# Perceiver block on one core: order of loads, weight splits and query products at the head, partial output sums in the last head pair, one expert slot loaded in the down groups

## What was changed

At the head, the weight of the queries is loaded in two halves directly behind the first two token blocks, and ScalarE and VectorE split each half between the token blocks; the statistics of the second token half come behind them. The first query groups are interleaved otherwise with the transposes of the second token half, the first query group of that half comes ahead of the first absorb products, and the third score block comes behind the first transposed probabilities. The low half of the value weight goes from VectorE to GpSimd. In the self attention, the last token block is transposed between the first two projections; in the last pair, the low half of the first output block goes from VectorE to GpSimd and its output products of seven head pairs are spread over the pair, in a PSUM bank of their own. In the mixture, the raw shared weights lie in the region of the third slot, the gate weight of that slot is loaded as soon as they are split, ahead of the outputs, the others in another order, and the second shared down product comes ahead of the transposes of the picks.

```diff
@@ -207,11 +208,11 @@
+                for n in range(2):
+                    half = slice(n * KD // 2, (n + 1) * KD // 2)
+                    sp.dma_start(wq_raw[:, half, :], wq[n * D // 2:(n + 1) * D // 2].rearrange("(k p) n -> p k n", p=P)).then_inc(wq_in[n], 16)
                 sp.dma_start(ident[:, :], ident_dram).then_inc(const_in, 16)
-                for g in range(2, GH):
-                    sp.dma_start(x[:, g, :], x_dram[g * P:(g + 1) * P, :]).then_inc(x_in[g], 16)
-                sp.dma_start(wq_raw[:, :, :], wq.rearrange("(k p) n -> p k n", p=P)).then_inc(w_in[0], 16)
-                for g in range(GH, G):
+                for g in range(2, G):
@@ -222,15 +223,15 @@
-                sp.wait_ge(w_lo, 2)
-                sp.dma_start(wo_raw[:, :, :], wo.rearrange("(k p) n -> p k n", p=P)).then_inc(w_in[2], 16)
+                load_ctxT(0, 2)
...
-                load_ctxT(0, 2)
+                sp.wait_ge(w_lo, 1)
+                sp.dma_start(wo_raw[:, :, :], wo.rearrange("(k p) n -> p k n", p=P)).then_inc(w_in[2], 16)
...
+                            pe.wait_ge(wq_lo, k // 2 + 1)
...
@@ -398,7 +401,9 @@
-                    if not first:
+                    if first:
+                        scores(g, 2)
+                    else:
@@ -438,22 +443,25 @@
+                queries(0, 0)
+                turn_tokens(GH)
+                queries(0, 1)
+                turn_tokens(GH + 1)
+                turn_tokens(GH + 2)
+                queries(0, 2)
+                turn_tokens(GH + 3)
+                queries(0, 3)
+                queries(1, 0)
                 pe.wait_ge(w_lo, 1)
-                for m in range(XP):
-                    queries(0, m)
-                    turn_tokens(GH + m)
-                pe.wait_ge(w_lo, 2)
...
-                queries(1, 0)
+                queries(1, 1)
                 absorb(0, 2)
-                queries(1, 1)
+                queries(1, 2)
...
-                queries(1, 2)
+                queries(1, 3)
                 scores(0, 1)
-                queries(1, 3)
-                scores(0, 2)
@@ -529,8 +537,6 @@
-                    if first:
-                        split_weights(3, wvh, wv_raw)
...
@@ -545,6 +551,8 @@
+                        if first:
+                            split_weights(3, wvh, wv_raw)
@@ -581,33 +589,41 @@
-                split_weights(0, wqh, wq_raw)
-                for g in range(GH):
-                    split_tokens(g)
+                for n in range(2):
+                    act.wait_ge(wq_in[n], 16)
+                    half = slice(n * KD // 2, (n + 1) * KD // 2)
+                    act.activation(wqh[:, half, :], wq_raw[:, half, :], ACT.Copy).then_inc(wq_hi, 1)
+                    for g in range(n * 2, n * 2 + 2):
+                        split_tokens(g)
+                split_ctxT(0, 0)
                 roots(1)
+                act.wait_ge(last_in, 16)
+                act.activation(lasth[:, :], last_raw[:, :], ACT.Copy).then_inc(last_hi, 1)
+                copy_queries(0)
+                split_tokens(GH)
                 split_weights(1, wkh, wk_raw)
-                split_ctxT(0, 0)
-                for m in range(XP):
-                    copy_queries(m)
-                    split_tokens(GH + m)
+                copy_queries(1)
+                split_tokens(GH + 1)
+                split_tokens(GH + 2)
+                copy_queries(2)
+                split_tokens(GH + 3)
+                copy_queries(3)
...
+                copy_queries(XP)
...
-                copy_queries(XP)
+                copy_queries(XP + 1)
...
-                act.wait_ge(last_in, 16)
-                act.activation(lasth[:, :], last_raw[:, :], ACT.Copy).then_inc(last_hi, 1)
-                copy_queries(XP + 1)
                 split_ctx(0, 0)
+                copy_queries(XP + 2)
...
-                copy_queries(XP + 2)
+                copy_queries(XP + 3)
@@ -794,35 +808,43 @@
+                def split_query_weights(n):
+                    dve.wait_ge(wq_hi, n + 1)
+                    half = slice(n * KD // 2, (n + 1) * KD // 2)
+                    dve.tensor_tensor(wql[:, half, :], wq_raw[:, half, :], wqh[:, half, :].bitcast(F32), ALU.subtract).then_inc(wq_lo, 1)
+
...
-                for g in range(2, GH):
-                    split_tokens(g - 2)
-                    center(g)
-                split_weights(0, wqh, wql, wq_raw)
-                for g in range(GH - 2, GH):
-                    split_tokens(g)
+                split_tokens(0)
+                center(2)
+                split_tokens(1)
+                center(3)
+                split_query_weights(0)
+                split_tokens(2)
+                split_tokens(3)
+                split_query_weights(1)
...
+                dve.wait_ge(last_hi, 1)
+                dve.tensor_tensor(lastl[:, :], last_raw[:, :], lasth[:, :].bitcast(F32), ALU.subtract).then_inc(last_lo, 1)
+                split_tokens(GH)
                 split_weights(1, wkh, wkl, wk_raw)
-                for g in range(GH + 2, G):
-                    split_tokens(g - 2)
-                    center(g)
-                for g in range(G - 2, G):
-                    split_tokens(g)
+                center(GH + 2)
+                split_tokens(GH + 1)
+                center(GH + 3)
+                split_tokens(GH + 2)
+                split_tokens(GH + 3)
...
-                dve.wait_ge(last_hi, 1)
-                dve.tensor_tensor(lastl[:, :], last_raw[:, :], lasth[:, :].bitcast(F32), ALU.subtract).then_inc(last_lo, 1)
...
+                def group(g, first, last):
...
+                    if first:
+                        pool.wait_ge(w_hi, 3)
+                        pool.tensor_tensor(wvl[:, :, :], wv_raw[:, :, :], wvh[:, :, :].bitcast(F32), ALU.subtract).then_inc(wv_lo, 1)
@@ -963,6 +992,11 @@
+                def project(g, ks):
+                    for k in ks:
+                        mm = products(pe, ps[:, sum_bank(g), :], (aoh[g % 2][:, k, :], aol[g % 2][:, k, :]), (woh[:, k, :], wol[:, k, :]), k == 0, k == NP - 1)
+                    return mm
+
...
@@ -991,12 +1025,17 @@
+                    if last:
+                        pe.wait_ge(part_lo, 1)
+                        project(0, (0, 1, 2))
...
+                    if last:
+                        project(0, (3, 4))
@@ -1007,32 +1046,25 @@
-                        elif s:
-                            pe.wait_ge(ao_odd, p)
                         for g in range(G):
-                            mm = products(pe, ps[0:DH, (4, 6)[s] + g // 4, g % 4 * P:(g % 4 + 1) * P],
+                            mm = products(pe, ps[0:DH, ((2, 4) if last else (4, 6))[s] + g // 4, g % 4 * P:(g % 4 + 1) * P],
...
-                projected(0, 1, 0)
...
+                pe.wait_ge(wo_lo, NP - 1)
                 pair(NP - 1, True)
-                pe.wait_ge(wo_lo, NP)
-
...
-                        mm = products(pe, ps[:, g % 2, :], (aoh[g % 2][:, k, :], aol[g % 2][:, k, :]), (woh[:, k, :], wol[:, k, :]), k == 0, k == NP - 1)
-                    return mm
...
@@ -1043,8 +1075,8 @@
-                pe.wait_ge(part_lo, 1)
-                project(0, range(NP - 1))
+                project(0, (5, 6))
+                pe.wait_ge(wo_lo, NP)
...
-                    copy_values(p, 0)
-                    act.wait_ge(shifted, p + 1)
-                    act.activation(prob[:, :, :, :], prob[:, :, :, :], ACT.Exp).then_inc(exp_done, 1)
-                    copy_values(p, 1)
...
+                    copy_values(p, 0)
+                    act.wait_ge(shifted, p + 1)
+                    act.activation(prob[:, :, :, :], prob[:, :, :, :], ACT.Exp).then_inc(exp_done, 1)
+                    copy_values(p, 1)
...
-                split_projected(0, 0, 0)
-                split_projected(0, 1, 0)
...
+                split_projected(0, 0, 0)
...
+                split_projected(0, 1, 0)
...
-                    if last:
-                        dve.wait_ge(part_hi, 1)
-                        dve.tensor_tensor(aol[0][:, 0:NP - 1, :], ao[:, 0:NP - 1, 0:P], aoh[0][:, 0:NP - 1, :].bitcast(F32), ALU.subtract).then_inc(part_lo, 1)
...
-                    dve.tensor_copy(ao[0:DH, at, :].rearrange("p a n -> p (a n)"), ps[0:DH, 4:6, :].rearrange("p a n -> p (a n)")).then_inc(ao_even, 1)
+                    dve.tensor_copy(ao[0:DH, at, :].rearrange("p a n -> p (a n)"), ps[0:DH, 2 if last else 4:4 if last else 6, :].rearrange("p a n -> p (a n)")).then_inc(ao_even, 1)
...
-                split_projected(0, 1, 0, 1)
+                split_projected(0, 0, 0, 0)
...
+                split_projected(0, 1, 0, 1)
@@ -1289,6 +1318,8 @@
+                pool.wait_ge(part_hi, 1)
+                pool.tensor_tensor(aol[0][:, 0:NP - 1, :], ao[:, 0:NP - 1, 0:P], aoh[0][:, 0:NP - 1, :].bitcast(F32), ALU.subtract).then_inc(part_lo, 1)
@@ -1318,10 +1349,11 @@
+    s_raw = early("c_s_raw", [P, 2, KD, P], F32)
+    sd_raw = early("c_sd_raw", [P, D], F32)
```

(55 more changed lines are left out.)

## The program it belongs to

```python
def _L0_xattn_ref(x, context, mask, W_q, W_k, W_v, W_o, b_o):      # 8 heads of 64
    q = (x @ W_q).reshape(b, n, HEADS, DIM_HEAD)
    k = (context @ W_k).reshape(b, j, HEADS, DIM_HEAD)
    v = (context @ W_v).reshape(b, j, HEADS, DIM_HEAD)
    sim = jnp.einsum('bihd,bjhd->bhij', q, k) * scale
    sim = jnp.where(mask[:, None, None, :], sim, max_neg)
    attn = jax.nn.softmax(sim, axis=-1)
    out = jnp.einsum('bhij,bjhd->bihd', attn, v).reshape(b, n, INNER)
    return out @ W_o + b_o

def _L0_attn_ref(hidden_states, wq, wk, wv, wo, rel_bias):         # 16 heads of 64
    ...
    scores = jnp.einsum('bhqd,bhkd->bhqk', q, k) + position_bias
    attn = jax.nn.softmax(scores, axis=-1)
    out = jnp.einsum('bhqk,bhkd->bhqd', attn, v)
    return out.transpose(0, 2, 1, 3).reshape(b, s, INNER) @ wo

def _L0_ffn_ref(hidden_states, gate_w, Wg, Wu, Wd, Sg, Su, Sd):    # E = 16, T = 1024, C = 128, I = 2048, IS = 1024
    scores = jax.nn.softmax(flat_x @ gate_w.T, axis=-1).T
    topk_weight, topk_idx = jax.lax.top_k(scores, C)
    xg = flat_x[topk_idx]
    h = jax.nn.gelu(jnp.einsum('ecd,eid->eci', xg, Wg), approximate=False) * jnp.einsum('ecd,eid->eci', xg, Wu)
    eo = jnp.einsum('eci,edi->ecd', h, Wd) * topk_weight[..., None]
    flat_out = jnp.zeros_like(flat_x).at[topk_idx.reshape(-1)].add(eo.reshape(-1, d))
    shared = jax.nn.gelu(hidden_states @ Sg.T, approximate=False) * (hidden_states @ Su.T) @ Sd.T
    return flat_out.reshape(b, s, d) + shared

x = x + _L0_xattn_ref(_layernorm(x), ctx_768, mask_BxS2_bk0, ...)
x = x + _L0_attn_ref(_layernorm(x), ...)
x = x + _L0_ffn_ref(_layernorm(x), ...)
```

## Baseline

| | before |
|---|---|
| runs | 1363.76, 1362.53, 1357.47 us |
| median | 1362.53 us |
| the profiled execution | 1357.25 us |
| its span | 1355.5 us |
| PE / weight loads / DVE / ACT / POOL busy | 95% / 81% / 76% / 55% / 24% |
| granted TensorE clock, mean | 0.98 |

### One profiled run, no edit

The page is one execution under the profiler, slowest core; times in us unless marked ns, Lnnn a source line. Parts: engine busy times, 40 slices in busy tenths (PEclk is TensorE's granted clock), DMA queues, the critical chain, the costliest instruction groups (busy, mean ns, idle before and its releaser), DMA issues.

```text
span 1355.5 us, 21687 instructions
## 1 busy us (share of the span) xinstructions
PE 1287.1 (95%) x7914; PEld 1091.5 (81%) x7914; DVE 1026.8 (76%) x1395; ACT 751.9 (55%) x943; POOL 321.4 (24%) x205
## 2 busy tenths in 40 slices
PE   5889999998799999898999999999999999999996
PEld 4789999998588888785787878888888888888885
DVE  6467777776456556564898489999999999999994
ACT  3465565556233443432323277777777777777772
POOL 0244444441021121101231002222222222111212
PEclk9899999999889999998999999999999999999999
DMA  6233233331011111003520199999999999999971
GB/s 236 75 109 92 87 87 89 92 94 33 24 40 54 31 39 39 25 25 115 211 70 24 57 416 412 407 357 377 377 366 361 376 386 370 371 371 359 381 281 20
DMA packets 77054, 262.10 MB, mean 193 GB/s; under 512 B 6808, under 2 KB 40504, under 8 KB 52312
## 3 DMA queue, kind: packets, MB, share of 16 engines
q1 hardware_dynamic: 73432, 253.19, 50.4%
q0 software_dynamic: 3584, 8.39, 2.7%
HBM read 252.98 MB, written 8.59 MB: 193 GB/s over the span
## 4 chain that ended last, share of the span: by engine, by line
PE 50%; DVE 2%; issue 1%; DMA 1%; ACT 0%; POOLq 0%; SPq 0%; POOL 0%; DVEq 0%; ACTq 0%
PE ps L43 16%; PE ps L45 16%; PE ps L44 16%; PE ps L1519 2%; PE ps L1504 1%; DMA c_slots<-in_wu 1%; DVE c_best_at L1718 0%; DVE c_score L1724 0%; DVE c_slots_lo L1769 0%; DVE c_best L1720 0%; DVE c_hsl L1736 0%; DVE c_htl L1764 0%; DVE c_hs L1709 0%; ACT c_weh L1637 0%; POOLq L1384 0%
## 5 line engine op out<-in xcount | busy, mean ns | idle before, releaser
L1769 DVE TENSOR_TENSOR c_slots_lo<-c_slots,c_weh 128x2048 fp32r<-128x2048 f32 x128 | 287.6, 2287 | 10.9 <-ACT c_weh L1637 10.9
L1637 ACT ACTIVATE c_weh<-c_slots 128x2048 fp32r<-128x2048 f32 x128 | 238.1, 1910 | 4.7 <-PE ps L45 2.1
L43 PE MATMUL ps<-c_weh,c_xgtl 128*128 128x512 f32 x512 | 205.2, 401 | 0.0
L45 PE MATMUL ps<-c_weh,c_xgth 128*128 128x512 f32 x512 | 200.0, 391 | 0.0
L44 PE MATMUL ps<-c_slots_lo,c_xgth 128*128 128x512 f32 x512 | 199.6, 390 | 0.0
L1637 ACT ACTIVATE c_wdh<-c_slots 128x2048 fp32r<-128x2048 f32 x64 | 122.8, 1918 | 136.7 <-PE ps L45 136.7
L1769 DVE TENSOR_TENSOR c_slots_lo<-c_slots,c_wdh 128x2048 fp32r<-128x2048 f32 x64 | 146.2, 2284 | 0.0
L1863 POOL TENSOR_TENSOR c_pool_stand<-ident 128x1 f32<-128x1 f32 x16 | 31.7, 1983 | 348.0 <-DVE c_eo L1779 348.0
L45 PEld LDWEIGHTS ps<-c_weh,c_xgth 128*128 128x128 f32 x512 | 96.1, 188 | 20.7
L44 PEld LDWEIGHTS ps<-c_slots_lo,c_xgth 128*128 128x128 f32 x512 | 96.4, 188 | 18.4
L43 PEld LDWEIGHTS ps<-c_weh,c_xgtl 128*128 128x128 f32 x512 | 96.3, 188 | 18.0
(11 more groups left out here) (283 smaller groups left out, 3488.7 us busy)
## 6 DMA issues: line engine op xcount, KB each, us to landing
c_slots<-in_wg SPq DMA_DIRECT2D x64, 1024.0 KB, 7.0
c_slots<-in_wu SPq DMA_DIRECT2D x64, 1024.0 KB, 7.0
c_slots<-in_wd SPq DMA_DIRECT2D x64, 1024.0 KB, 6.8
ctxT_raw<-in_ctxT SPq DMA_DIRECT2D x32, 385.5 KB, 3.3
ctx_raw<-in_ctx SPq DMA_DIRECT2D x32, 384.0 KB, 3.2
x<-in_x SPq DMA_DIRECT2D x8, 256.0 KB, 6.7
b_wqk_raw<-in_attn_wq SPq DMA_DIRECT2D x8, 256.0 KB, 3.0
b_wqk_raw<-in_attn_wk SPq DMA_DIRECT2D x8, 256.0 KB, 3.3
```

The source lines that it names most:

```text
L43: pe.matmul(out, wl, xh, start=start, stop=False)
L45: return pe.matmul(out, wh, xh, start=False, stop=stop)
L1637: act.activation(hi, slots[n][:, a], ACT.Copy).then_inc(we_hi[a], 1)
L1769: dve.tensor_tensor(slots_lo[n][:, a], slots[n][:, a], hi.bitcast(F32), ALU.subtract).then_inc(we_lo[a], 1)
```

## A guess before measuring

TensorE, busy for 95% of the span, was taken as the bound, with its idle gaps and the slow clock behind them to win. Terms summed to 16 us off 1362.5, less 1.5 us taken back: 1348 us, range 1341 to 1357.

## On the chip

Change in run time: -1.5%.

| | before | after |
|---|---|---|
| median of four runs each, taken side by side | 1363.13 us | 1340.66 us |
| ratio of the times, 95% interval | | 0.9847 [0.9807, 0.9887] |
| the profiled execution | 1357.25 us | 1340.47 us |
| its span | 1355.5 us | 1338.7 us |
| mean granted TensorE clock | 0.980 | 0.988 |

One of the four runs after took 2232 us at a granted clock of 0.685; it is not in the ratio, and the median of the other three is 1340.47 us. The kernel is faster by 1.5% (1.1 to 1.9%). The two profiled executions are 16.8 us apart, less than the 22.5 us of the medians; the last experiment is about that.

The account below looks back on a forecast made before the run.

Parts of the forecast that it names:

- discount for waits that move: Whole kernel: 1.5 us taken back from the summed gains of 16 us, for waits that move rather than vanish.
- the term for the head of the self attention: Self attention: waits of 1.6 and 1.4 us for the last token block filled by the second projection, 2.5 us less.
- The start value: Whole kernel: the time before the change, 1362.5 us, from which the forecast gains were taken off.
- Cross attention, 6 us forecast: Head: a query group of the second token half fills the 2.15 us gap, third score block moved; net 6 us less.
- gap of over 1 us ahead of the fifth token transpose: Head: later statistics, behind an earlier query weight load and two splits, open a new TensorE gap of over 1 us.
- Last pair, 3.5 us forecast: Self attention: partial output products fill waits of 1.7 and 2.7 us, VectorE loses a subtraction; 3.5 us less.
- Picks, 2 us forecast: Mixture: the 2.1 us wait for the last pick is covered by the second shared down product; 2 us less.
- Expert slot, 2 us forecast: Mixture: gate and up weights land one transfer earlier, worth the 1.9 us htl wait and some slow clock; 2 us less.
- The strongest other way: Head: later statistics open a longer gap, half clock for 10 us or more, softmax waits eat later gains; about 1364 us.

Follow-up runs that it names:

- the last experiment: The kernel before with VectorE's two small copies of each pick round made additions of a zero in PSUM, against the kernel before: ratio 0.9997 [0.9978, 1.0016].

## Looking back

### Why the prediction was right, and where its sizes were off

The main cause: the change filled or shortened idle gaps of TensorE, the engine that sets the end, in five places, and took away slow clock behind them. Of the 16.8 us between the two profiled executions, 10.4 us are idle time of TensorE (68.4 to 58.0 us) and 6.4 us are a shorter busy time for the same 7914 matmuls, as the mean granted clock rose from 0.980 to 0.988. The three parts of the change, each alone, gave ratios of 0.9949 (cross attention), 0.9931 (self attention) and 0.9969 (mixture); their product is 0.9850, and the whole change measured 0.9847 [0.9807, 0.9887]. So they add up within the intervals, and nothing was given back between the stages that the runs could tell.

- **The sum.** The terms made 16 us, 14.5 us after a discount for waits that move, so a time of 1348 us, with 1341 to 1357. Measured were 1340.66 us and a ratio of 0.9847, that is 20.9 us (15.4 to 26.3) of 1362.5. The direction and the mechanism held, and the terms come near the 16.8 us between the two profiles; against the runs the sum was too small, and the time lies 0.3 us below the low end. The steps that failed are the term for the head of the self attention, which left the clock out (2.5 us forecast, 4.4 measured), and the discount of 1.5 us, since the new waits of 1.5 and 0.8 us did come and yet every stage with a term but the cross attention gained what was forecast or more. The start value of 1362.5 us, of three runs, is a matter of its own, below.
- **Cross attention, 6 us forecast.** The two profiles give 4.8 us, this part alone 7.7 us by its profile at the same instruction and 6.9 us by its runs: right in size. In the changed kernel the 4.8 us are 2.3 us less idle time and 2.5 us less busy time for the same products. That the slow clock costs the head time beyond the gap was right: with nine useless products in the gap, and nothing that TensorE waits for made earlier, the kernel took 1351.25 us against 1357.34 us, and its cross attention ended 3.8 us earlier. Two details were wrong. There was no gap of over 1 us ahead of the fifth token transpose, since the first query group began 0.35 us later and its products were spaced at half speed until 24.2 us (22.1 before), so that it ended just when the later statistics were ready; a gap of 1.1 us came ahead of the seventh. And the query group in the gap is not enough: with the order of the queries alone changed the ratio was 0.9978 [0.9952, 1.0003], because the wait for the third context grew from 1.6 to 4.9 us. The changed head also sends that context's load out at 40.4 us, where before it went out at 56.3 us behind a store that waited, and there the wait is 0.5 us; that this is what makes the order pay fits the rows, but no run moved the load alone. Loading and splitting the query weight in halves, which the prediction counted as a cost, was neither cost nor gain (0.9955 without the halves, 0.9949 with them).
- **Head of the self attention, 2.5 us forecast.** It gave 4.4 us. The two waits for the last token block, now filled, were 3.0 us, a new one for the low half of a value weight took 0.8 us, and TensorE's busy time for the same products fell from 44.2 to 41.9 us, which is clock: the prediction took the waits off and left out the half clock there.
- **Last pair, 3.5 us forecast.** It gave 3.5 us: 1.7 us of wait for the block probabilities and 2.2 of the 2.7 us for their low halves were filled, and 1.5 us came back as a new wait for the low half of the output blocks. The rest, 1.1 us, is clock: before, the window from 570 to 580 us stood at 0.83.
- **Picks, 2 us forecast.** The wait of 2.1 us for the last pick went, covered by a second down product of the shared network, and the stretch of the shared outputs is 2.2 us shorter.
- **Expert slot, 2 us forecast.** The wait for the low half of the first expert's transposed hidden rows fell from 1.9 to 0.3 us and the stretch of the experts is 3.0 us shorter, the rest being clock: before, the window from 790 to 800 us stood at 0.83. That part is partly luck of the profile: in seven profiles without this part of the change the wait was 1.8 to 2.0 us, but the slow clock followed it in four (569.9 to 570.1 us for the stretch) and not in three (568.4 to 568.5 us); with it the stretch took 566.9 and 566.8 us. So it is worth 1.6 us, and 3.1 us where the slow clock would have come. Between the picks and the self attention 0.9 us were lost again, in the stretch of the shared hidden rows, of which a copy of the picks that was held for 2.4 us instead of 1.9 accounts for 0.5.
- **The start value.** The first three runs of the kernel before had a median of 1362.5 us, but in the two later sessions it ran at 1357.3 and 1356.5 us in the median, with 22 of 63 runs in a group some 6 us above the others. The profile of before (1357.25 us) is of the lower group. That fits with medians that are 22.5 us apart and profiles that are 16.8 us apart, though the changed kernel has only three runs to set beside it. What makes the upper group is not settled. A candidate is small VectorE copies of the picks, stretched while GpSimd runs a subtraction, which in three profiles of partly changed kernels went with about 5 us more in that stretch (112.5 to 113.0 us against 107.6). With those copies replaced by additions, 11 of 12 runs lay in the lower group, but so did 23 of 29 runs of the kernel before in that session. The slow clock that follows the first expert's wait in some executions, worth 1.5 us, adds to the spread.
- **The strongest other way,** a longer gap ahead of the second token half with a long slow clock, did not come: from 25 to 70 us the granted clock is 1.00 in the changed kernel.

### What to carry to other kernels

Where TensorE sets the end, price an idle gap by its own length and by the half clock that may follow it; a few useless products in the gap are a cheap test of that second price before any work is reordered. Moving work into a gap brings the next wait forward: look in the issuing engine's list for what stands ahead of the next load, and move that with it. Compare stretches between the same instructions in both traces, not only the totals, since a stretch that the change does not touch can differ by 5 us from one profile to the next.

### What the runs showed of the hardware

- A gap of 2.15 us on TensorE, then products 64 rows deep, went with a granted clock of 0.59, 0.50 and 0.89 in the three windows of 5 us from 35 us; with the gap filled all three read 1.00. The lines of the kernel before:

```profile
35.00:40.00 5.00, 4.08 (x38) 4.11 (x40) 1.36 (x3) 1.79 (x3) 1.73 (x1) 0.59 0.01 3
40.00:45.00 5.00, 5.00 (x22) 4.11 (x22) 1.99 (x4) 1.09 (x2) 0.00 (x0) 0.50 0.00 0
45.00:50.00 5.00, 5.00 (x38) 3.96 (x37) 1.29 (x2) 2.54 (x4) 0.00 (x0) 0.89 0.00 0
```

- Such a gap does not always bring the slow clock. The gap of 2.15 us was followed by it in all four profiles that have it; one of 1.8 to 2.0 us in the first expert, ahead of products 128 rows deep, was followed by it in four of seven, and the stretch was 1.5 us longer in those.
- A VectorE copy of 16x8 fp32 takes 0.16 us alone and up to 2.39 us (in the changed kernel) when it starts inside a GpSimd subtraction of 2.40 us; both end together. An addition of one operand in PSUM and one in SBUF took at most 0.16 us in all 16 rounds. The Trainium skill's page "SBUF — State Buffer", section "Who interferes with whom", calls the contended port pair an exclusive lock, and the trace agrees.
- How often the copies are hit differs between executions: three profiles had a mean copy of 723 to 749 ns and five had 240 to 336 ns, with the same picks and splits in all eight. The phase between the two loops is the likely reason; no run set it.
- In the first query group of the changed kernel the clock record reads 1.00, yet its products follow each other by 0.43 us, as at half clock, and by 0.23 us only from 24.2 us on (22.1 us before): there the spacing tells the speed, and the record does not.
